# A two-layer graph network: the last sums stored in two halves, copies and node work in another order

## The edit

The last group's four stores become two, each of half a row (528 and 560 bytes an edge where there were 264, 264, 264 and 296), and the counts on their semaphore follow. ScalarE takes the second half of group 23 and the maxima of group 24 ahead of its work on the last group, and copies the last group's first quarter before its last decay. GpSimd waits for the first half of group 24's scans before its first copy, for the second before the second. The node products of a part are made in two halves, each releasing its turns; the exponentials of the second and third part move to earlier places in ScalarE's order; the feed-forward is split, and the third part's turns and head products stand between the first part's two products; the third part's first norm stands ahead of the first part's second norm.

```diff
@@ -339,9 +339,9 @@
                 else:
                     sp.wait_ge(late_taken, 2)
                 sp.dma_start(edges_of(sums1)[:, 16 * g:16 * g + 16, :], sums1_by_edge[g % 2]).then_inc(sums1_out[g % 2], 16)
-            for q in range(4):
-                sp.wait_ge(piece_taken, q + 1)
-                cols = last_rows(q) if q < 3 else slice(Z1 // 4 * 3, SUM1)
+            for half in range(2):
+                sp.wait_ge(piece_taken, 2 * half + 2)
+                cols = slice(0, Z1 // 2) if half == 0 else slice(Z1 // 2, SUM1)
                 sp.dma_start(edges_of(sums1)[:, J - 16:J, cols], sums1_by_edge[(G16 - 1) % 2][:, :, cols]).then_inc(sums1_out[(G16 - 1) % 2], 16)
             for k, part in enumerate(thirds):
                 sp.wait_ge(result, k + 1)
@@ -401,15 +401,15 @@
             pool.memset(end_rows, 0.0).then_inc(agg_set, 1)
             late = G16 - 2
             pool.wait_ge(m_taken, late + 1)
-            pool.wait_ge(scanned1, 4 * late + 4)
             for half in range(2):
+                pool.wait_ge(scanned1, 4 * late + 2 * half + 2)
                 rows = slice(Z1 // 2 * half, Z1 // 2 * half + Z1 // 2)
                 pool.tensor_copy(sums1_by_edge[late % 2][:, :, rows], z_[late % 3].rearrange("p (n j) -> p j n", j=17)[:, 1:17, rows]).then_inc(late_taken, 1)
             pool.wait_ge(z_taken, 2 * G16 - 4)
             pool.memset(agg1[:, :, Z1:SUM1], -BIG).then_inc(agg_set, 1)
             pool.wait_ge(agg_set, 3)
             pool.wait_ge(sums1_out[0], 8 * G16)
-            pool.wait_ge(sums1_out[1], 8 * G16 + 48)
+            pool.wait_ge(sums1_out[1], 8 * G16 + 16)
             gather_row(end_rows, sums1, head_end[:, 0:1], EP - 1, heads_landed)
             pool.wait_ge(merged_ready, 1)
             pool.indirect_dma_start(sums1, bass.IndirectOffsetOnAxis(ap=head_end[:, 0:1], axis=0), merged,
@@ -808,7 +808,7 @@
             dve.tensor_tensor(rows_of(merged), rows_of(merged), rows_of(end_rows), ALU.add).then_inc(merged_ready, 1)
 
             dve.wait_ge(sums1_out[0], 8 * G16)
-            dve.wait_ge(sums1_out[1], 8 * G16 + 48)
+            dve.wait_ge(sums1_out[1], 8 * G16 + 16)
             dve.wait_ge(merged_out, 16)
             over_n = lambda v, n: v.unsqueeze(3).to_broadcast([P, n, HEADS, C])
             row_of = lambda v, part: v.unsqueeze(1).to_broadcast([P, part.stop - part.start, C])
@@ -826,15 +826,17 @@
                 step(dve.scalar_tensor_tensor(out=best, in0=best, scalar=1e-16, in1=e[:, 1], op0=ALU.add, op1=ALU.add))
                 step(dve.reciprocal(best, best))
                 step(dve.tensor_tensor(e, e, best.unsqueeze(1).to_broadcast([P, 2, n, HEADS]), ALU.mult))
-                dve.tensor_tensor(zs[:, part], node_sums[:, part, :, 0:C], over_n(e[:, 0], n), ALU.mult)
-                dve.tensor_tensor(xs_self[:, part], hn[:, part, :].unsqueeze(2).to_broadcast([P, n, HEADS, C]),
-                                  over_n(e[:, 1], n), ALU.mult).then_inc(scaled1, 1)
+                for some in (slice(part.start, part.start + 4), slice(part.start + 4, part.stop)):
+                    n, of = some.stop - some.start, slice(some.start - part.start, some.stop - part.start)
+                    dve.tensor_tensor(zs[:, some], node_sums[:, some, :, 0:C], over_n(e[:, 0, of], n), ALU.mult)
+                    dve.tensor_tensor(xs_self[:, some], hn[:, some, :].unsqueeze(2).to_broadcast([P, n, HEADS, C]),
+                                      over_n(e[:, 1, of], n), ALU.mult).then_inc(scaled1, 1)
 
             def first_norm(k):
                 part = thirds[k]
                 n = part.stop - part.start
                 dve.wait_ge(gat_done, k + 1)
-                dve.wait_ge(scaled1, k + 1)
+                dve.wait_ge(scaled1, 2 * k + 2)
                 dve.tensor_tensor(nt[:, part, :], nt[:, part, :], banks[:, 3, 0:C * n].rearrange("p (a c) -> p a c", c=C), ALU.add).then_inc(gat_read, 1)
                 dve.wait_ge(gat_read, k + 1)
                 layer_norm(hn[:, part, :], nt[:, part, :], agg[:, part, :], part)
@@ -860,8 +862,8 @@
             first_norm(0)
             node_weights(2)
             first_norm(1)
+            first_norm(2)
             second_norm(0)
-            first_norm(2)
             second_norm(1)
             second_norm(2)
 
@@ -1115,19 +1117,20 @@
                                ACT.Copy).then_inc(piece_taken, 1)
 
             end = G16 - 1
+            take_sums1(end - 2, 1)
+            keep_max(end - 1)
             take_values(end)
             take_exps(end)
             weight_column(end)
             carry_sums(end - 1)
-            decays(end, 0)
-            decays(end, 1)
-            keep_max(end - 1)
-            take_sums1(end - 2, 1)
-            decays(end, 2)
+            for q in range(3):
+                decays(end, q)
+            keep_max(end)
+            take_piece(0)
             decays(end, 3)
-            keep_max(end)
-            for q in range(4):
-                take_piece(q)
+            take_piece(1)
+            take_piece(2)
+            take_piece(3)
             act.wait_ge(tail_diffs, 1)
             act.activation(tails[:, 4:7, :], tails[:, 1:4, :], ACT.Exp).then_inc(tail_exps, 1)
 
@@ -1160,28 +1163,26 @@
                     ins = act.activation(hid1_at(k, A - 1), banks[:, 5, 3 * P:4 * P], ACT.Relu, bias=b1_s[:])
                 ins.then_inc(ffn_out, 1)
 
-            first_of, second_of, third_of = (pairs_of(part) for part in thirds)
             node_exp(0)
-            for g in first_of:
+            take_rows(0)
+            node_exp(1)
+            for g in range(1, 5):
                 take_rows(g)
-            node_exp(1)
             variance_root(thirds[0])
-            for g in second_of[0:2]:
-                take_rows(g)
+            take_rows(5)
             node_exp(2)
-            for g in second_of[2:4]:
-                take_rows(g)
+            take_rows(6)
+            take_rows(7)
             take_quads(0)
             relus(0)
+            take_rows(8)
             variance_root(thirds[1])
-            for g in third_of[0:3]:
+            for g in range(9, 13):
                 take_rows(g)
-            variance_root(thirds[0])
-            for g in third_of[3:5]:
-                take_rows(g)
+            variance_root(thirds[2])
             take_quads(1)
             relus(1)
-            variance_root(thirds[2])
+            variance_root(thirds[0])
             take_quads(2)
             relus(2)
             variance_root(thirds[1])
@@ -1350,8 +1351,8 @@
             def gat(k):
 
                 part = thirds[k]
-                pe.wait_ge(scaled1, k + 1)
                 for g in pairs_of(part):
+                    pe.wait_ge(scaled1, 2 * k + 1 if 2 * g < part.start + 4 else 2 * k + 2)
                     turn_rows(g)
                     if g == pairs_of(part)[0]:
                         if k:
@@ -1370,7 +1371,7 @@
                     ins = pe.transpose(banks[0:quad.shape[1], 5, P * n:P * n + P], quad, ident_s[:])
                 ins.then_inc(nodes_turned, 1)
 
-            def ffn(k):
+            def ffn1(k):
 
                 first = quads(thirds[k])[0]
                 pe.wait_ge(nodes_out, k + 1)
@@ -1388,6 +1389,9 @@
                 if k == 2:
                     ins = pe.matmul(banks[:, 5, 3 * P:4 * P], f1_s[0:C, :], node_q[0:C, 6 * P:7 * P], start=True, stop=True)
                 ins.then_inc(ffn_done, 1)
+
+            def ffn2(k):
+
                 pe.wait_ge(ffn_out, k + 1)
                 if k:
                     pe.wait_ge(ff_read, k)
@@ -1399,12 +1403,13 @@
             gat(0)
             gat(1)
             turn_quads(0)
-            ffn(0)
+            ffn1(0)
             gat(2)
-            turn_quads(1)
-            ffn(1)
-            turn_quads(2)
-            ffn(2)
+            ffn2(0)
+            for k in (1, 2):
+                turn_quads(k)
+                ffn1(k)
+                ffn2(k)
 
 
 def kernel(x, src, dst, edge_attr_10, edge_attr_3, edge_weight, L0_gnn_W1, L0_gnn_W2, L1_gnn_W_gat, L1_gnn_att_src,
```

## What the kernel has to compute

```python
h = jnp.maximum(_layernorm(x, axis=-1), 0.0)          # nodes, 32
xp = (h @ W_gat).reshape(n, H, C)                      # H=8, C=32
alpha = jax.nn.leaky_relu(a_src[src] + a_dst[dst], 0.2)
m = jax.ops.segment_max(alpha, dst, num_segments=n)
ea = jnp.exp(alpha - m[dst])
denom = jax.ops.segment_sum(ea, dst, num_segments=n)
msg = xp[src] * (ea / (denom[dst] + 1e-16))[..., None]
out = jax.ops.segment_sum(msg, dst, num_segments=n).mean(axis=1) + bias_gat
h1 = layer_norm(out + h, g1, be1)
ff = jax.nn.relu(h1 @ w1 + b1) @ w2 + b2
x = x + layer_norm(ff + h1, g2, be2)
```

## Where the time went without the edit

| | us |
|---|---|
| median of three timed runs | 1426.69 (1426.29 to 1427.92) |
| profiled execution, its time | 1421.79 |
| its span | 1420.0 |
| VectorE busy | 1081.0 (76%) |
| GpSimd busy | 946.4 (67%) |
| ScalarE busy | 714.6 (50%) |
| TensorE matmuls busy | 632.9 (45%) |

### Its profile

One profiled execution on the slowest core, in us unless ns is written; L12 is line 12 of the kernel. 1 busy time (PEld: TensorE's weight loads), 2 busy tenths in 40 slices (PEclk: granted clock), 3 DMA queues, 4 the chain that ended last, 5 costly groups with the idle time before them and its releaser, 6 DMA issues.

```text
span 1420.0 us, 13528 instructions
## 1 busy us (share of the span) xinstructions
PE 632.9 (45%) x4173; PEld 279.2 (20%) x4173; DVE 1081.0 (76%) x1212; ACT 714.6 (50%) x1166; POOL 946.4 (67%) x945
## 2 busy tenths in 40 slices
PE   6239999999999999997100000000000000000286
PEld 5213333333333333332000000000000000000175
DVE  9628999999999999997414877787778777883264
ACT  0025555655555555554000567766777667763022
POOL 0777777777777777760777777777777777752510
PEclk9999999999999999999555555555555555555576
DMA  9031111111111111110121134433443344329200
GB/s 290 11 86 25 39 46 40 40 45 40 39 39 39 46 39 39 47 29 23 18 65 20 28 138 145 145 105 123 145 145 120 108 145 145 136 85 188 81 23 12
DMA packets 78737, 111.05 MB, mean 78 GB/s; under 512 B 49985, under 2 KB 65389, under 8 KB 75338
## 3 DMA queue, kind: packets, MB, share of 16 engines
q1 hardware_dynamic: 48282, 88.50, 18.6%
q0 software_dynamic: 30384, 21.69, 7.7%
HBM read 34.78 MB, written 75.45 MB: 78 GB/s over the span
## 4 chain that ended last, share of the span: by engine, by line
POOL 32%; issue 23%; PE 22%; DVE 16%; ACT 4%; DMA 3%; POOLq 0%; DVEq 0%; ACTq 0%; SPq 0%
POOL area_b L398 27%; PE banks L1242 9%; DVE area_b L590 6%; PE banks L1252 3%; PE banks L1222 2%; DVE area_b L569 2%; DMA sums<-area_a 2%; POOL at_starts L377 2%; PE banks L1200 1%; DVE area_b L759 1%; POOL agg L359 1%; POOL at_starts L390 1%; PE banks L1336 1%; ACT area_a L915 1%; DVE area_b L571 1%
## 5 line engine op out<-in xcount | busy, mean ns | idle before, releaser
L368 POOL DMA_INDIRECT area_a<-node_table,src_s x416 | 432.6, 1040 | 126.9 <-issue 119.8
L398 POOL DMA_INDIRECT area_b<-src_table,src_s x416 | 397.6, 956 | 126.8 <-issue 126.8
L590 DVE TENSOR_TENSOR area_b<-banks,area_b 128x1024 f32<-128x1024 f32 x312 | 370.5, 1215 | 15.8 <-PE banks L1242 12.5
L1242 PE MATMUL banks<-area_b 32*128 32x512 f32 x1248 | 289.9, 649 | 8.5 <-DVE area_b L590 5.5
L1321 PE MATMUL banks<-ident_s,chain_area 128*8 128x128 f32 x1 | 0.4, 377 | 574.1 <-DVE chain_area L786 574.1
L759 DVE TENSOR_TENSOR_SCAN area_b<-banks,area_b 128x1122 f32<-128x1122 f32 x100 | 241.0, 2469 | 0.1
L1085 ACT ACTIVATE area_a<-area_b 128x2112 f32<-128x2112 f32 x48 | 188.2, 3920 | 0.0
L1252 PE MATMUL banks<-area_b 128*32 128x512 f32 x1248 | 166.6, 607 | 0.0
L1063 ACT ACTIVATE banks<-area_e 128x1056 f32<-128x1056 f32 x104 | 107.0, 1045 | 58.6 <-DVE area_b L759 58.1
L935 ACT ACTIVATE area_b<-banks 128x512 f32<-128x512 f32 x104 | 61.5, 592 | 122.3 <-PE banks L1222 122.3
L1242 PEld LDWEIGHTS banks<-area_b 32*128 32x128 f32 x1248 | 94.0, 185 | 140.4 <-issue 50.8
(11 more groups left out here) (235 smaller groups left out, 1104.2 us busy)
## 6 DMA issues: line engine op xcount, KB each, us to landing
sums<-area_a SPq DMA_DIRECT2D x25, 2176.0 KB, 6.9
at_starts<-area_a SPq DMA_DIRECT2D x1, 6656.0 KB, 21.9
area_a<-node_table,src_s POOLq DMA_INDIRECT x416, 2.3
area_a<-at_starts SPq DMA_DIRECT2D x26, 256.0 KB
sums<-area_a SPq DMA_DIRECT2D x26, 256.0 KB
area_b<-src_table,src_s POOLq DMA_INDIRECT x416
area_b<-emb SPq DMA_DIRECT2D x104, 20.0 KB
at_starts<-zero_f SPq DMA_DIRECT2D x1, 1664.0 KB, 10.0
```

Source lines behind the costliest of these rows:

```text
L368: pool.indirect_dma_start(xs_ring[:, c % AHEAD, j % TC, :], None, node_table0, bass.IndirectOffsetOnAxis(ap=src_s[:, j:j + 1], axis=0)).th ...
L398: pool.indirect_dma_start(rows1[:, g % SLOTS, j % 16, :], None, src_table1, bass.IndirectOffsetOnAxis(ap=src_s[:, j:j + 1], axis=0)).then_ ...
L590: dve.tensor_tensor(prod[:, c % 4, ORDER[o]], rep[:, n % 2], hid[:, c % 2, :].unsqueeze(1).to_broadcast([P, 2, CE]), ALU.mult).then_inc(pr ...
L1242: ins = pe.matmul(rep[:, n % 2, k, :], w_u[rows, slot, :], x_t[rows, c % 2, :], start=True, stop=True)
```

## Expected

No engine's throughput was taken as the bound; a chain of waits in two stretches set the end. Last stores 4 + 9 = 13 us plus nodes 9 made 22 us off 1426.69: 1405 us, range 1396 to 1415.

## On the chip

The edit saved 1.6% of the run time.

The kernel after takes 1402.43 us (1401.83 to 1405.62), the kernel before beside it 1426.49 us: 24.1 us less, ratio 0.9836, 95% interval 0.9823 to 0.9848. The predicted 1405 us, range 1396 to 1415, holds it.

What follows compares the result with a forecast made beforehand.

Steps and rivals of the forecast that it cites:

- Half rows: Last group's stores: half as many packets at the same 40 ns, landing about 7 us after the copy instead of 16.31; 9 us.
- Older copies ahead: ScalarE's 4.64 us idle takes the older copy, GpSimd's group 24 copy starts 4.5 us earlier, last quarter copy ends 4 earlier.
- Node work: Node stage: shorter exponential wait, halved products, third part's turns not behind 3.62 us of feed-forward; 9 us after some comes back.
- the one named first: VectorE's 8.05 us wait for the second part's exponential, behind four row copies on ScalarE, now one: most of it goes.
- The halved products: Node products made in halves: TensorE starts some 2 us earlier.
- the second norms, crowded behind the third part: Node stage: the second norms crowd behind the third part and give some of the gain back; no separate size.
- The way to a slower end: Half stores keep 16 us and third part's turns delay feed-forward products beyond the exponential's gain: about 1431 us; slower, chance 0.03.
- the other outcome named: Last stores: halves move no faster per byte than quarters, first term about 5 us, time 1413; no chance of its own.

## Afterwards

### Why the prediction was right, and where one of its steps was not

The kernel became 24.1 us faster, 1426.49 to 1402.43 us, for two causes of about the same size. Storing the last group of sums in two half rows instead of four quarter rows alone brings 12.9 us (1427.46 to 1414.56), and the new order of the node work alone 12.5 us (1427.46 to 1414.95). The third part of the change, the older copies moved ahead, alone brings 1.95 us (1425.51). The three add up to 27.4 us, and the full change brings 3.3 less: there the moved copies stop VectorE on the path that sets the end, and the same kernel with that stop removed took 5.3 us less (1397.17, its runs from 1396.35 to 1402.27).

- **Half rows, forecast to bring 9 us.** Right in direction, too small in size, and the price it was worked from did not hold. The prediction priced a packet of 528 bytes like one of 264, at 40 ns, and had the last half land about 7 us after its copy. It landed 6.61 us after it in the full change, and 8.64 us after it where the stores alone were changed and the two halves moved together; the last quarter had taken 16.31. That is 7.7 to 9.7 us in the traces, near the 9, against 12.9 us in timed runs. The profile that the prediction read may be the reason, an execution of 1421.79 us, below every timed run: in a kernel with the same stores and only the node work changed, the last quarter took 19.71 us, not 16.31. The tails of the timed runs have no trace, so this is not shown.

  There is no single price of a packet here. Estimated from the rates in the traces, a 528-byte packet on one of 16 engines costs 16 x 528 / 300,000 us = 28 ns at the 300 GB/s of the kernel after; a 264-byte packet costs 47 ns at 90 GB/s, but 19 ns at the 225 GB/s of a first quarter that moved alone. With the quarters kept but each issued after the one ahead had landed, the first and the last moved at 220 to 250 GB/s nearly to their end, and the two middle ones fell under 100 and took 8.8 and 8.6 us. So it is the middle of the row that is slow there; the short row by itself and the stores in flight together are both ruled out as the whole cause, and what slows the middle quarters stays open.

- **Older copies ahead, forecast to bring 4 us by ending the last copy about 4 us earlier.** This step failed. The last copy ended 3.7 us later, at 1298.64 instead of 1294.96. ScalarE had the idle time for its copy, and GpSimd's copy of the group before started 4.5 us earlier, both as forecast; what was missed is what that copy then runs beside, VectorE's scan and addition that make the last group's exponents. These two took 4.11 and 3.82 us instead of 0.44 and 0.29. With GpSimd held until the exponents were made, and nothing else changed, they took 0.44 and 0.29 us again and the kernel 1397.17 us, 5.3 less than the full change. In the trace both stopped instructions have every input in the on-chip buffers (SBUF), as the copy has, while products and scans that read the accumulators ran beside the same copy at their usual 1.20 and 2.49 us. The Trainium skill, "SBUF — State Buffer", section "SBUF: two separate sides", says that GpSimd and VectorE share one pair of ports under an exclusive lock, held for a whole instruction, and that a VectorE operation with two inputs in SBUF needs it; the trace agrees, as each of the two ended within 0.3 us of the end of a copy.

- **Node work, forecast to bring 9 us.** Right in mechanism, too small in size: 12.5 us alone. Its largest piece is the one named first, the wait of 8.05 us for the second part's exponential behind four row copies; it became 0.33 us, and putting that one call back cost 8.2 us of time. In the traces TensorE's clock is part of that: with the call put back TensorE stood idle for 2.95 us and ran the second part's first turns at its lower level, 1.2 GHz (0.63 us a pair), as the kernel before did after 5.09 us, where the kernel after ran them without a gap at 2.4 GHz (0.39 us a pair). The halved products started TensorE 2.4 us after VectorE's first product instead of 4.5, as forecast. From the first gather to the end the profile before shows 107.4 us, that of after 97.7, and three other kernels with all of this node work 94.4, 94.7 and 97.6; part of that spread is told below. The forecast that the second norms, crowded behind the third part, take something back fits the traces, though no run tests it alone: from VectorE's takeover of the third part's products to the end it is 25.2 us before and 28.0 after, while from the first gather to that takeover the time fell from 82.2 to 69.7.

- **The way to a slower end**, half stores keeping their 16 us and the third part's turns holding back the feed-forward, did not come about: 6.61 us, and the first part's second products ran off the chain in 1.95 us. The 1431 us named for it had no sum behind it. Of the other outcome named, halves no faster per byte than the quarters, the price was off: at the 100 GB/s that the prediction used, the last half would land some 13.5 us after its copy, which leaves about 7 us for stores and copies together and not 5.

That the total came out within 3 us of the forecast 1405 is partly luck: two terms that were too small, by 3.9 and 3.5 us, outweighed one that was counted as a gain of 4 and, beside the half stores, was none. In the profiles the first gather starts at 1305.07 with only the halves, and at 1306.12 with the copies moved as well.

### What to carry to other kernels

Before work is moved into one engine's idle time, look at what its earlier end releases on other engines, and lay that work beside what runs there then: here 1.95 us were all that was left of a plausible 4, and one wait, placed to keep GpSimd off VectorE's buffer-to-buffer instructions, was worth 5.3 us. On the path that sets the end a store cut into fewer pieces can be worth more than an early start: two halves beat four quarters by 12.9 us though the first of them leaves later. Look at each piece's rate by itself before a cause is named: stored one at a time, only the two middle quarters were slow here. A call in the program order of an engine that is mostly idle can cost as much as a large transfer (8.2 us for one exponential behind three copies too many).

### What was not expected of the hardware

TensorE's granted clock differed between executions of the same sequence of work. Windows over the third part's turns, first of the kernel after, then of the one with GpSimd held back, both starting some 52 us after the first gather; columns are window, its length, busy time of PE, PEld, DVE, ACT and POOL, granted clock, DMA share, GB/s:

```profile
1358.00:1376.00 18.00, 17.46 (x124) 16.17 (x123) 6.73 (x14) 6.00 (x10) 0.00 (x0) 0.81 0.00 0
```

```profile
1352.00:1370.00 18.00, 16.62 (x138) 15.15 (x138) 9.31 (x22) 6.08 (x11) 0.00 (x0) 0.97 0.00 0
```

In the first the clock fell to its lower level, 1.2 GHz, for a stretch behind the first feed-forward products, and the third part's products were taken over by VectorE 69.7 us after the first gather (1306.12 to 1375.80); in the second, with nearly all at 2.4 GHz, 65.5 us after it (1300.18 to 1365.71). TensorE had waited 0.47 us for ScalarE ahead of those products in both, so nothing in this stretch of the program tells the two apart; earlier, in the second 3 us of TensorE's node work, the grant had been 0.62 in the first and 0.99 in the second, and whether that bears on the fall is not shown. That is 4.2 us between two executions of the same node work. Two further kernels with this node work fall on either side: 0.81 over the same stretch with the quarters stored one at a time, and 97.6 us from the first gather to the end; 0.99 with only the node work changed, and 94.7 us.

Rows of 264 bytes do not move at one rate. Stored one at a time, the first quarter of the row held some 225 GB/s nearly to its end, and the two middle quarters began near 220, fell under 100 and took 8.8 and 8.6 us; the last, with rows of 296 bytes, held up to 251 GB/s and took 5.98 us. No run here tells why.
